# Transposing the attention probabilities by DMA instead of on TensorE, in seven of eight passes

## The chip, the cores and the metric

The kernel runs on one core of a Trainium2 chip. The metric is the time of one execution on the device in microseconds (us): before the change 660.83 us, the median of three runs (660.36 to 661.13). The engines of a core are named PE (TensorE, the matmuls; PEld is its weight loads), ACT (ScalarE), DVE (VectorE), POOL (GpSimd) and SP (SyncE, which here only issues DMAs). Each engine takes its own instructions strictly in the order in which they are written; between engines, semaphores order the work.

## The reference

```
xn = layernorm(x)                                  # x: 2 x 512 tokens x 512
q, k, v = xn @ wq.T, xn @ wk.T, xn @ wv.T          # 32 query heads, 8 key/value heads of 128
s = q k^T / sqrt(128), masked to j <= i and i - j < 64
p = softmax(s);  o = p v;  attn = o @ wo.T
logits = xn @ W_gate + b_gate; the two best of 8 experts of each token
y = mean over the two of relu(xn @ W_e[e] + b_e[e])
out = x + attn + y
```

All of it is 32-bit. The window of 64 keys means that 32 queries need 96 keys.

## The kernel before

The 32-bit products are made from halves: a value is split in a rounded part `hi` (written by ACT) and the rest `lo` (value minus `hi`, on DVE or POOL), and PE runs three matmuls for each product, hi by hi, hi by lo and lo by hi (`product`). The scores alone are whole 32-bit matmuls, which the profile shows as two instructions each.

After a part ahead of the loop (layer norm, transposed rows `xT`, all of V, the router) the kernel runs eight passes, one for each key/value head with its four query heads. In a pass a step `s` handles a unit: 128 tokens, that is four tiles of 32 queries by four heads (128 rows) by 96 keys. Eight units make a pass, and the pass has ten steps, since a unit is finished two steps after its scores. Beside the attention each pass computes ten items (the K and Q projections of the other half of the tokens and of the next pass, `item`), three tiles of expert rows (`expert`, steps 2, 4 and 7) and the output projection of each unit (`output_hi`, `output_lo`).

A unit goes through the engines as follows. PE makes the scores (L1262). DVE scales and masks them (L1015, L1017, L1021), and takes the row maxima (L1026). ACT takes the exponential in four instructions with the row sums (L745). DVE divides by the sums (L1048, L1050). PE transposes the four tiles of probabilities with the identity into the bank `p_pt` (L1273), ACT writes `pT_hi` (L732), DVE `pT_lo` (L1033), and PE multiplies with V, six matmuls of 256 columns into the bank `p_o` (`heads`, L1079). ACT then writes `oT_hi` (L771), DVE `oT_lo` (L1001), PE the output projection (L1217, L1223), and DVE adds it to `acc` (L984). `heads` of unit u stands on PE at the end of step u+1, its output projection in step u+2.

The order of the work is written out by hand: each engine has a loop over the steps (`a_step` on ACT, `a_pass` on the others), and tables say in which step an item, an expert tile or the joining of its rows is done (`ITEMS`, `JOIN_STEP`, `X_STEP`, `Y_STEP`). Weights come by DMA in chunks, issued by SP in one fixed order; ACT writes their `hi` (`hi`, L616) and POOL their `lo` (L482).

The rows of an expert tile are already transposed by DMA: SP issues a DMA transpose of 128 x 1024 16-bit words (`rows_transposed`, L318), which gives the low and the high half words of each value as separate planes, and ACT writes the two planes side by side into 32-bit words (`rows_joined`, two copies, L715 and L717). `rows_hi` (L722, L723) then brings them to PSUM and writes their `hi`, DVE's `rows_lo` (L990) their `lo`.

## Time and profile before

| what | value |
|---|---|
| median of three runs | 660.83 us |
| the profiled execution | 660.34 us, of which span 658.6 us |
| PE busy | 651.2 us (99%) |
| ACT, DVE, POOL busy | 387.3, 311.7, 300.5 us |
| granted TensorE clock, mean | 0.999 of full speed (2.4 GHz) |
| a pass in the middle (231.2 to 305.0) | 73.80 us, PE busy 73.80 |

An engine's busy time is the time in which an instruction of it runs; the idle time of an engine that is not the bound costs nothing. In the rows of the timeline a line gives the start in us from the beginning of the span, the duration in us, the engine, the line of the kernel, the operation, the tile written and the tiles read, the shape, how many instructions were merged, and in brackets how long the engine had been idle and which instruction released it. Instructions of one engine overlap a little, so the distance from one start to the next is what an instruction costs its engine.

### The profile page before, as it was taken

Reading aid. Unit: us, or ns where it says so; the run is one execution under the profiler, and the core shown is the slowest. Engines: PE = TensorE matmul, PEld = TensorE weight load, DVE = VectorE, ACT = ScalarE, POOL = GpSimd, SP = SyncE. Lnnn points to the kernel's source line nnn. Section 1 sums busy time; section 2 is a strip of 40 time slices with the busy share of each in tenths; the row PEclk is TensorE's granted clock in tenths of the full one; section 3 lists DMA queues with packets and bytes.
Section 4 is the critical chain, followed back from the end, with each engine's and each line's share of the span. In section 5 each row is a group of like instructions: output and inputs, shape, how many; then the busy total and the mean of one; then the engine's idle time right before and its main releaser. Section 6 shows DMA issues by size and latency. Waiting matters only on the chain.

```text
span 658.6 us, 11103 instructions
## 1 busy us (share of the span) xinstructions
PE 651.2 (99%) x3516; PEld 558.5 (85%) x3516; DVE 311.7 (47%) x628; ACT 387.3 (59%) x974; POOL 300.5 (46%) x279
## 2 busy tenths in 40 slices
PE   8999999999999999999999999999999999999997
PEld 8888878888888888888888888888888888888886
DVE  6746046532555246532555246532555246532564
ACT  4562288635883368635883368635883378635752
POOL 3172165721763265622763266622763166623624
PEclk9999999999999999999999999999999999999999
DMA  8766957516691468516681567516781568416534
GB/s 295 294 258 256 272 153 206 127 33 203 160 212 39 120 195 208 123 32 203 171 201 38 135 185 207 118 32 203 172 200 38 142 184 207 111 34 203 113 94 178
DMA packets 89155, 104.60 MB, mean 159 GB/s; under 512 B 30129, under 2 KB 60849, under 8 KB 89137
## 3 DMA queue, kind: packets, MB, share of 16 engines
q1 hardware_dynamic: 83360, 89.96, 46.4%
q0 software_dynamic: 5776, 14.42, 11.2%
q8 instruction: 9, 0.15, 0.1%
q14 instruction: 10, 0.07, 0.0%
HBM read 77.09 MB, written 21.23 MB: 149 GB/s over the span
## 4 chain that ended last, share of the span: by engine, by line
PE 90%; issue 4%; DVE 1%; POOL 1%; DMA 1%; SPq 0%; ACT 0%; POOLq 0%; DVEq 0%
PE p_item L1079 30%; PE p_out L1217 17%; PE p_y L1079 9%; PE p_out L1223 9%; PE p_scores L1262 8%; PE p_o L1079 7%; PE p_item L1124 5%; PE p_pt L1273 4%; DMA stage<-in_wkv 1%; POOL w_e_lo L482 1%; PE p_scores L1162 1%; POOL w_o_lo L482 1%; DVE w_o_lo L816 0%; PE p_y L1217 0%; PE p_y L1173 0%
## 5 line engine op out<-in xcount | busy, mean ns | idle before, releaser
L482 POOL TENSOR_TENSOR w_e_lo<-stage,w_e_hi 128x1024 fp32r<-128x1024 f32 x46 | 114.1, 2600 | 128.0 <-ACT w_e_hi L616 127.9
L745 ACT ACTIVATE ring<-ring,nmax 128x96 f32<-128x96 f32 x256 | 93.0, 367 | 29.6 <-DVE nmax L1026 29.6
L1079 PE MATMUL p_item<-xT_hi,w_q_hi 128*128 128x512 f32 x256 | 103.8, 406 | 0.0
L1079 PE MATMUL p_item<-xT_hi,w_q_lo 128*128 128x512 f32 x256 | 100.2, 391 | 0.0
L1217 PE MATMUL p_out<-w_o_hi,oT_hi 128*128 128x512 f32 x252 | 99.2, 394 | 0.9 <-POOL w_o_lo L482 0.9
L1079 PE MATMUL p_item<-xT_lo,w_q_hi 128*128 128x512 f32 x256 | 99.9, 390 | 0.0
L1217 PE MATMUL p_out<-w_o_lo,oT_hi 128*128 128x512 f32 x252 | 98.2, 390 | 0.0
L984 DVE TENSOR_TENSOR acc<-p_out,acc 128x512 f32<-128x512 f32 x63 | 43.3, 688 | 106.5 <-PE p_out L1223 106.5
L488 POOL TENSOR_TENSOR carry<-iota_e 128x1 f32<-128x1 f32 x69 | 17.4, 252 | 140.5 <-ACT y L768 115.5
L771 ACT CAST oT_hi<-p_o 128x512 fp32r<-128x512 f32 x64 | 37.3, 584 | 58.6 <-PE p_o L1079 58.6
L1223 PE MATMUL p_out<-w_o_hi,oT_lo 128*128 128x512 f32 x252 | 67.5, 389 | 0.0
L1262 PE MATMUL p_scores<-kT,qT 128*128 128x96 f32 x512 | 65.8, 271 | 0.0
L1262 PEld LDWEIGHTS p_scores<-kT,qT 128*128 128x128 f32 x512 | 63.9, 192 | 1.2
L732 ACT CAST pT_hi<-p_pt 128x512 fp32r<-128x512 f32 x64 | 37.7, 589 | 40.7 <-PE p_pt L1273 40.7
L1001 DVE TENSOR_TENSOR oT_lo<-p_o,oT_hi 128x512 fp32r<-128x512 f32 x64 | 44.2, 690 | 32.5 <-ACT oT_hi L771 29.5
L1079 PEld LDWEIGHTS p_item<-xT_hi,w_q_lo 128*128 128x128 f32 x256 | 48.1, 188 | 11.0
L626 ACT COPY qT<-p_item 128x512 f32<-128x512 f32 x64 | 37.1, 579 | 33.5 <-PE p_item L1079 33.5
L1033 DVE TENSOR_TENSOR pT_lo<-p_pt,pT_hi 128x512 fp32r<-128x512 f32 x64 | 44.0, 687 | 26.5 <-ACT pT_hi L732 26.5
L1217 PEld LDWEIGHTS p_out<-w_o_hi,oT_hi 128*128 128x128 f32 x252 | 47.3, 188 | 10.6 <-POOL w_o_lo L482 1.1
L1079 PE MATMUL p_o<-pT_hi,v 128*128 128x256 f32 x256 | 56.0, 282 | 0.0
L1223 PEld LDWEIGHTS p_out<-w_o_hi,oT_lo 128*128 128x128 f32 x252 | 47.2, 188 | 9.9
L1079 PEld LDWEIGHTS p_item<-xT_lo,w_q_hi 128*128 128x128 f32 x256 | 48.3, 189 | 8.5
(179 smaller groups left out, 1342.2 us busy)
## 6 DMA issues: line engine op xcount, KB each, us to landing
stage<-in_we SPq DMA_DIRECT2D x46, 512.0 KB, 4.7
stage<-in_wq SPq DMA_DIRECT2D x16, 512.0 KB, 5.4
v<-v_rows SPq DMA_DIRECT2D x32, 256.0 KB, 3.3
stage<-in_wo SPq DMA_DIRECT2D x16, 512.0 KB, 7.1
be_b<-in_be SPq DMA_DIRECT2D x23, 256.0 KB, 4.0
v_rows<-qT SPq DMA_DIRECT2D x16, 256.0 KB, 2.1
v_rows<-v_low SPq DMA_DIRECT2D x16, 256.0 KB, 2.7
v<-v_rows SPq DMA_DIRECT2D x32, 128.0 KB, 3.3
```

Of the source, the lines that this page charges most:

```text
L482: nc.gpsimd.tensor_tensor(lo_ap, staged(name), F(hi_ap), ALU.subtract).then_inc(w_split, 1)
L626: nc.scalar.copy(qT[:, b, :, n, :], src[:, :].rearrange("p (j q) -> p j q", j=NQ)).then_inc(item_out, 1)
L732: nc.scalar.copy(pT[0][:, :, :, :].rearrange("p j h q -> p (j h q)"), p_pt[:, :]).then_inc(pt_hi, 1)
L745: e = nc.scalar.activation(pr[:, s % 2, c, :], pr[:, s % 2, c, :], ACT.Exp, bias=nmax[:, s % 2, c:c + 1], scale=1.0, accum_out=rsum[:, s % ...
L771: nc.scalar.copy(oT[0][:, :, :].rearrange("p h (c q) -> p c h q", c=4), p_o[:, :].rearrange("p (c h q) -> p c h q", c=4, h=HG)).then_inc(o ...
L984: nc.vector.tensor_tensor(acc[:, u, :], src[:, :], acc[:, u, :], ALU.add).then_inc(out_acc, 1)
L1001: nc.vector.tensor_tensor(oT[1][:, :, :].rearrange("p h (c q) -> p c h q", c=4), p_o[:, :].rearrange("p (c h q) -> p c h q", c=4, h=HG), F ...
L1033: nc.vector.tensor_tensor(pT[1][:, :, :, :].rearrange("p j h q -> p (j h q)"), p_pt[:, :], F(pT[0])[:, :, :, :].rearrange("p j h q -> p (j ...
L1079: ins = nc.tensor.matmul(out_ap, a, b, start=(n == 1), stop=(n == 3 * len(terms)))
L1217: nc.tensor.matmul(output_bank(u, last)[:, :], oT[0][:, h, :], w_o[n][:, h, :], start=(h + n == 0), stop=False)
L1223: ins = nc.tensor.matmul(output_bank(u, last)[:, :], oT[1][:, h, :], w_o[0][:, h, :], start=False, stop=(h == HG - 1))
L1262: ins = nc.tensor.matmul(p_scores[:, c, 0, 0:KW], qT[:, b, 4 * t + c, :, :], kT[:, b, keys], start=True, stop=True, skip_group_check=True)
```

## The change

In the first seven passes the probabilities no longer go through PE to be transposed. DVE writes the divided probabilities to PSUM and from there, in two copies, to a buffer in SBUF in which the low and the high half words of each value stand in separate planes (`p_planes`); SP issues a DMA transpose of that buffer (`p_transposed`); ACT puts the two transposed planes together to whole 32-bit words (`p_joined`, two copies) and takes the place of the copy `pT_hi`; `pT_lo` is dropped. V is kept whole instead of in two halves, and `heads` multiplies whole 32-bit operands: two matmuls, shown as four instructions, instead of six. `heads` of unit u moves from step u+1 to step u+2, its output projection to step u+3, so that a pass has eleven steps; the items of the tables move by a step in places. The last pass keeps the transposes on PE, with whole `pT` and V. SP's loop over the passes is written out.

```diff
+LONG = T + 3
-ITEMS = {0: [(1, 0), (1, 1)], 1: [(1, 2), (1, 3)], 3: [(1, 4)],
-         5: [(2, 0)], 6: [(2, 1)], 8: [(2, 2), (2, 3)], 9: [(2, 4)]}
-ITEM_AHEAD = (0, 1, 8)
+ITEMS = {0: [(1, 0), (1, 1)], 1: [(1, 2), (1, 3)], 2: [(1, 4)],
+         5: [(2, 0)], 6: [(2, 1)], 8: [(2, 2)], 9: [(2, 3)], 10: [(2, 4)]}
+ITEM_AHEAD = (0, 1)
...
+            def p_transposed(g, u):
+
+                n = g * T + u
+                sp.wait_ge(p_split, 2 * (n + 1))
+                if n >= 2:
+                    sp.wait_ge(pt_out, FREE + n - 1)
+                sp.dma_start(pT_planes[n % 2][:, :, :], p_planes[n % 2][:, :, :, :].rearrange("p h j n -> p (h j n)"),
+                             transpose=True).then_inc(p_turned[n % 2], 16)
...
+            def p_joined(g, u):
+
+                b = u % 2
+                act.wait_ge(p_turned[b], P_FREE + g * (8 * T) + 16 * (u // 2 + 1))
+                act.wait_ge(o_mm, unit(g, u))
+                joined = pT[:, :, :, :].rearrange("p j h q -> p (j h q)").bitcast(u16).rearrange("p (a c h) -> p a c h", a=4, h=2)
+                nc.scalar.copy(joined[:, :, :, 0], pT_planes[b][:, 0:4, :]).then_inc(pt_low, 1)
+                act.wait_ge(pt_low, g * T + u + 1)
+                nc.scalar.copy(joined[:, :, :, 1], pT_planes[b][:, 4:8, :]).then_inc(pt_out, 1)
...
-                if 1 <= s <= T:
-                    act.wait_ge(pt_mm, unit(g, s))
-                    nc.scalar.copy(pT[0][:, :, :, :].rearrange("p j h q -> p (j h q)"),
-                                   p_pt[:, :]).then_inc(pt_hi, 1)
...
-                if s == 4 and not last:
+                if s == 4:
                     for name in FIRST[1:]:
                         hi(name, arrived(g, name))
+                if 2 <= s <= T + 1:
+                    p_joined(g, s - 2)
+                if tile_at(JOIN_STEP, s, last) is not None:
+                    rows_joined(g, JOIN_STEP[s], last)
...
+                        nc.vector.tensor_tensor(p_whole.rearrange("p (c n) -> p c n", c=4), pr[:, s % 2, :, :], over(rinv, 4, KW),
+                                                ALU.mult).then_inc(p_norm, 1)
+                        dve.wait_ge(p_norm, unit(g, s + 1))
+                        dve.wait_ge(p_turned[s % 2], P_FREE + g * (8 * T) + 16 * (s // 2))
+                        parts = p_whole.bitcast(u16).rearrange("p (j i n h) -> p i h j n", j=2, i=2, h=2)
+                        for i, at in enumerate((0, KS)):
+                            nc.vector.tensor_copy(p_planes[s % 2][:, :, :, at:at + KW], parts[:, i, :, :, :]).then_inc(p_split, 1)
...
-                pe.wait_ge(pt_lo, unit(g, u + 1))
+                pe.wait_ge(pt_out, unit(g, u + 1))
                 pe.wait_ge(o_lo, unit(g, u))
                 if t == 0:
-                    pe.wait_ge(v_in[b], 96 * (g + 1))
+                    pe.wait_ge(v_in[b], 48 * (g + 1))
                 for jj in range(2):
-                    ins = product(p_o[:, jj * 256:(jj + 1) * 256],
-                                  [(cut(v, A, b, t, jj, A), cut(pT, A, jj, A, A))])
+                    ins = nc.tensor.matmul(p_o[:, jj * 256:(jj + 1) * 256], v[:, b, t, jj, :], pT[:, jj, :, :], start=True, stop=True)
...
+                    if s >= 3:
+                        output_hi(g, s - 3, last)
+                        output_lo(g, s - 3, last)
+                    if 2 <= s <= T + 1:
+                        heads(g, s - 2)
```

Two places of the program show how the instructions now stand.

On ACT, step 2 of a pass before: `pT_hi` of unit 1 stands first, ahead of the exponential of unit 2, and the instruction before `oT_hi` is the activation of the expert tile.

```order
L732 CAST pT_hi<-p_pt 128x512 [waits pt_mm]
L743 REGISTER_ALU
L745 ACTIVATE ring,rsum<-ring,nmax 128x96 [waits s_max]
L745 ACTIVATE ring,rsum<-ring,nmax 128x96 x3
L713 ISA
L715 COPY planes<-planes 128x512 [waits xt_in]
L716 ISA
L717 COPY planes<-planes 128x512 [waits x_low]
L767 REGISTER_ALU [waits y_bias]
L768 ACTIVATE y<-p_y 128x512 [waits y_added]
L771 CAST oT_hi<-p_o 128x4x4x32 [waits o_mm]
```

The same step of ACT in the changed kernel, from the exponential of unit 2 (L777) to `oT_hi` of unit 0 (L805); L755 and L757 are `p_joined` of unit 0, L739 and L741 `rows_joined`, L650 the copy of an item.

```order
L777 ACTIVATE ring,rsum<-ring,nmax 128x96 [waits s_max]
L777 ACTIVATE ring,rsum<-ring,nmax 128x96 x3
L645 REGISTER_ALU
L650 COPY qT<-p_item 128x16x32 [waits item_mm]
L752 ISA
L755 COPY pT<-pT_planes 128x512 [waits o_mm,p_turned0]
L757 COPY pT<-pT_planes 128x512 [waits pt_low]
L739 COPY planes<-planes 128x512 [waits xt_in]
L740 REGISTER_ALU
L741 COPY planes<-planes 128x512 [waits x_low]
L802 ACTIVATE y<-p_y 128x512 [waits y_added,y_bias]
L805 CAST oT_hi<-p_o 128x4x4x32 [waits o_mm]
```

What `heads` waits for moved from ahead of the exponential and of the item's copy to behind both.

On DVE, from the end of step 2 into step 3 before: `oT_lo` of unit 1, then the scores of unit 3 and their maxima, then `pT_lo` of unit 2.

```order
L1001 TENSOR_TENSOR oT_lo<-p_o,oT_hi 128x4x4x32 [waits o_hi]
L1010 REGISTER_ALU
L1021 SCALAR_TENSOR_TENSOR ring<-p_scores,mask 128x4x96 [waits pt_mm,s_mm]
L1026 TENSOR_REDUCE nmax<-ring 128x4 [waits s_read]
L1033 TENSOR_TENSOR pT_lo<-p_pt,pT_hi 128x512 [waits pt_hi]
L1048 RECIPROCAL p_pt<-rsum 128x4 [waits p_exp,pt_lo]
L1050 TENSOR_TENSOR ring<-ring,p_pt 128x4x96 [waits p_inv]
```

The same place of DVE in the changed kernel: `oT_lo` of unit 0 (L1063), the scores of unit 3 (L1084), their maxima (L1087), and after the exponential the division (L1096) and the two copies into planes (L1102).

```order
L1063 TENSOR_TENSOR oT_lo<-p_o,oT_hi 128x4x4x32 [waits o_hi]
L1074 REGISTER_ALU
L1084 SCALAR_TENSOR_TENSOR ring<-p_scores,mask 128x4x96 [waits s_mm]
L1087 TENSOR_REDUCE nmax<-ring 128x4 [waits s_read]
L1094 RECIPROCAL p_scores<-rsum 128x4 [waits p_exp]
L1096 TENSOR_TENSOR p_pt<-ring,p_scores 128x384 [waits p_inv]
L1102 COPY p_planes<-p_pt 128x4x96 [waits p_turned1,p_norm]
L1102 COPY p_planes<-p_pt 128x4x96
```

The scores of a step still stand behind the `oT_lo` of the step before; `pT_lo` is gone, and the copies into planes have come in behind the division.

## Rows read from the trace of the kernel before

**Rows 1.** The page: busy time by engine, and the granted clock by slice.
```profile
PE 651.2 (99%) x3516; PEld 558.5 (85%) x3516; DVE 311.7 (47%) x628; ACT 387.3 (59%) x974; POOL 300.5 (46%) x279
...
PEclk9999999999999999999999999999999999999999
```

**Rows 2.** Busy time by window: window, its length, engines, granted clock, DMA share, GB/s.
```profile
231.20:305.00 73.80, 73.80 (x398) 63.42 (x397) 33.95 (x64) 45.19 (x116) 35.00 (x29) 1.00 0.56 144
...
78.28:153.85 75.57, 74.26 (x397) 63.37 (x397) 33.34 (x63) 49.87 (x122) 35.02 (x29) 1.00 0.55 142
```

**Rows 3.** Timeline of PE, two stretches of one pass.
```profile
241.37 1.03 PE L1262 MATMUL p_scores<-kT,qT 128*128 128x96 f32 x8
242.18 0.47 PE L1079 MATMUL p_y<-w_e_hi,xgT_hi 128*128 128x512 f32 x1
...
255.74 0.28 PE L1079 MATMUL p_o<-pT_hi,v 128*128 128x256 f32 x1
...
256.45 1.03 PE L1262 MATMUL p_scores<-kT,qT 128*128 128x96 f32 x8
...
257.67 0.48 PE L1079 MATMUL p_y<-w_e_hi,xgT_hi 128*128 128x512 f32 x1
257.99 0.39 PE L1079 MATMUL p_y<-w_e_lo,xgT_hi 128*128 128x512 f32 x1
...
260.51 0.39 PE L1217 MATMUL p_out<-w_o_hi,oT_hi 128*128 128x512 f32 x1
```

**Rows 4.** Chain of waits, ahead of the loop: start, length, what.
```profile
45.09 1.75 PE p_y L1173 x16
```

**Rows 5.** Timeline of ACT, the same pass.
```profile
247.60 0.76 ACT L715 COPY planes<-planes 128x512 uint16<-128x512 uint16 x1
...
249.79 0.58 ACT L771 CAST oT_hi<-p_o 128x512 fp32r<-128x512 f32 x1
...
256.65 0.58 ACT L771 CAST oT_hi<-p_o 128x512 fp32r<-128x512 f32 x1 [0.95 <-PE p_o L1079]
...
259.11 0.38 ACT L745 ACTIVATE ring<-ring,nmax 128x96 f32<-128x96 f32 x1 [0.57 <-DVE nmax L1026]
...
260.56 1.98 ACT L616 CAST w_q_hi<-stage 128x1024 fp32r<-128x1024 f32 x2
262.44 0.58 ACT L768 ACTIVATE y<-p_y 128x512 f32<-128x512 f32 x1
...
268.45 0.56 ACT L624 COPY kT<-p_item 128x512 f32<-128x512 f32 x1
268.92 0.77 ACT L715 COPY planes<-planes 128x512 uint16<-128x512 uint16 x1
...
270.52 0.59 ACT L722 COPY p_y<-planes 128x512 f32<-128x512 f32 x1
...
271.64 0.58 ACT L771 CAST oT_hi<-p_o 128x512 fp32r<-128x512 f32 x1
```

**Rows 6.** Timeline of DVE, the same pass.
```profile
257.27 0.69 DVE L1001 TENSOR_TENSOR oT_lo<-p_o,oT_hi 128x512 fp32r<-128x512 f32 x1 [0.25 <-ACT oT_hi L771]
...
258.52 0.55 DVE L1026 TENSOR_REDUCE nmax<-ring 128x4 f32<-128x384 f32 x1
...
264.76 0.69 DVE L1001 TENSOR_TENSOR oT_lo<-p_o,oT_hi 128x512 fp32r<-128x512 f32 x1 [0.64 <-ACT oT_hi L771]
265.37 0.55 DVE L1021 SCALAR_TENSOR_TENSOR ring<-p_scores,mask 128x384 f32<-128x384 f32 x1
265.95 0.55 DVE L1026 TENSOR_REDUCE nmax<-ring 128x4 f32<-128x384 f32 x1
...
272.90 0.68 DVE L1001 TENSOR_TENSOR oT_lo<-p_o,oT_hi 128x512 fp32r<-128x512 f32 x1
```

**Rows 7.** DMA transposes of `planes`: issue on SP (ns min/median/max), landing, one alone.
```profile
L318 SPq DMA_TRANSPOSE planes<-ring x23: 1231/1279/2222, 77.5 to 610.0; - x23
...
DMA to landing us min/median/max: 2.0/5.7/8.3
...
planes<-ring SPq DMA_TRANSPOSE x1, 3.2
```

More of the change, by code:

```diff
@@ L397, in a_pass @@
                     sp.dma_start(slot_of(name), att[name](g)).then_inc(w_in[SLOT[name]], 16)
+                if not last:
+                    p_transposed(g, 0)
                 e = expert_of(g, 1)
@@ L403, in a_pass @@
                 rows_transposed(1)
+                if not last:
+                    p_transposed(g, 1)
                 expert_bias(g, 1, e)
@@ L430, in _ @@
             rows_transposed(0)
-            with sp.Fori(0, G - 1) as g:
+            for g in range(G - 1):
                 a_pass(g, False)
@@ new lines, in a_step @@
+                if tile_at(Y_STEP, s, last) is not None:
+                    c = Y_STEP[s]
+                    act.wait_ge(y_bias, tile(g, c) + 1)
+                    act.wait_ge(y_added, 16 * NZ + g * (16 * MP) + 16 * c)
+                    nc.scalar.activation(y[:, :], p_y[:, :], ACT.Relu, scale=0.5).then_inc(y_relu, 1)
+                if 2 <= s <= T + 1:
+                    act.wait_ge(o_mm, unit(g, s - 1))
+                    nc.scalar.copy(oT[0][:, :, :].rearrange("p h (c q) -> p c h q", c=4),
+                                   p_o[:, :].rearrange("p (c h q) -> p c h q", c=4, h=HG)).then_inc(o_hi, 1)
@@ new lines, in a_step @@
+                if s in (2, 4) and tile_at(Y_STEP, {2: 4, 4: 7}[s], last) is not None:
+                    act.wait_ge(y_mm, tile(g, s // 2))
+                    for name in (f"e{s // 2}a", f"e{s // 2}b"):
+                        hi(name, arrived(g, name, last))
+                if s == 3:
+                    act.wait_ge(item_mm, nth(g, 1, 1))
+                    hi("k", arrived(g, "k"))
+                if s == T + 1:
+                    rows_joined(g + 1, 0, False)
+                if s > T + 1:
+                    rows_hi(g + 1, 0)
@@ new lines, in last_step @@
+            def last_step(g, s):
+                last = True
+                mine = items_in(s, last)
+                ahead = int(s in OUT_AHEAD)
+                for half, i in mine[:ahead]:
+                    item(g, half, i)
+                if 1 <= s <= T:
+                    act.wait_ge(pt_mm, FREE + s)
+                    nc.scalar.copy(pT[:, :, :, :].rearrange("p j h q -> p (j h q)"), p_pt[:, :]).then_inc(pt_out, 1)
+                if s == 1:
+                    act.wait_ge(out_mm, unit(g, 0))
+                    for name in ("o0", "o1"):
+                        hi(name, arrived(g, name, last))
+                if s < T:
+                    act.wait_ge(s_max, unit(g, s + 1))
+                    for c in range(4):
+                        e = nc.scalar.activation(pr[:, s % 2, c, :], pr[:, s % 2, c, :], ACT.Exp,
+                                                 bias=nmax[:, s % 2, c:c + 1], scale=1.0,
+                                                 accum_out=rsum[:, s % 2, c:c + 1])
+                    e.then_inc(p_exp, 1)
+                if s == 0:
+                    act.wait_ge(y_mm, tile(g, 0))
+                    hi("e0a", arrived(g, "e0a", last))
+                for half, i in mine[ahead:]:
+                    item(g, half, i)
+                if s == 0:
+                    hi("e0b", arrived(g, "e0b", last))
@@ L977, in _ @@
             nc.vector.memset(pr_zero, 0.0)
+            for b in range(2):
+                nc.vector.memset(p_planes[b][:, :, :, KW:KS], 0)
             def add_out(g, u, last):
@@ L1007, in a_pass, with last_pass @@
+            def last_pass(g):
+                last = True
                 for s in range(STEPS):
@@ L1044, in a_pass @@
                     if s < T:
-                        dve.wait_ge(pt_lo, unit(g, s))
                         dve.wait_ge(p_exp, unit(g, s + 1))
```

235 lines of the change are left out of this document (140 added, 95 removed).

## The prediction

> **What bounds the kernel now.** I read the page's busy times first: PE is busy 99% of the span, at a granted clock of full speed in every slice, and ACT only 59% [rows 1]. Then the busy times by window: a pass in the middle takes 73.80 us and PE is busy for all of it, ACT for 45.19; the first pass takes 75.57, of which PE is busy 74.26 [rows 2]. So PE's own work sets the time, and a change that takes work from PE should pay, as long as nothing else becomes late. Whether it does is not in the shares; it is in the order in which each engine takes its work. So last I read the timelines of PE, ACT and DVE over one pass, start to start [rows 3, 5, 6], and followed one unit through the new order.
>
> **PE's own work.** From the scores to the next 512-column product takes 0.81 us without the transposes between (241.37 to 242.18) and 1.22 with them (256.45 to 257.67) [rows 3]: the four transposes cost 0.41 a unit, and go. The six matmuls of `heads` take 0.71 (255.74 to 256.45). The four instructions that replace them are whole 32-bit with 256 columns, which the trace does not show. From below: sixteen whole 32-bit instructions of 8 columns took 1.75, so one costs at least 0.109 [rows 4], four 0.44. From above: eight of 96 columns take 0.81, 0.10 each, and if all of that were columns, 256 of them would be 0.27, four 1.08. Between these lies the row of a 512-column matmul, 0.229 (257.99 to 260.51 is eleven of them), which is 256 columns taken twice by each instruction; I take that, 0.92 for four. The Trainium skill, page "FP8 and Floating Point Precision", section "TensorE Precision Notes", says that a true FP32 product needs four passes through the array; by that it would be four times 256 columns, an estimate of 0.92 too, which no run here shows yet.
>
> So a unit on PE costs 0.41 less and 0.21 more, a pass of eight 1.6 less: 72.2. If PE stayed the bound, that would be the gain.
>
> **The new chain.** PE executes `heads` of unit u at the end of step u+2, and there it waits for `p_joined` of unit u on ACT. On ACT this now stands behind the exponential of step u+2, and that waits for DVE's maxima, which wait behind `oT_lo` of unit u-1, which waits for `oT_hi` on ACT, which waits for `heads` of unit u-1. So from one `heads` to the next there is a closed chain through three engines. In the kernel before, the exponential was not in it. Its links, start to start:
> - `heads` 0.92, and 0.20 until ACT starts on its result (PE's next instruction 256.45, ACT 256.65) [rows 3, 5]: 1.12
> - `oT_hi` to `oT_lo`, 256.65 to 257.27 [rows 5, 6]: 0.62
> - `oT_lo` to the scores, 264.76 to 265.37: 0.61; scores to maxima, to 265.95: 0.58 [rows 6]
> - maxima to the exponential, 258.52 to 259.11: 0.59 [rows 5, 6]
> - the four exponentials, 259.11 to 260.56: 1.45 [rows 5]
> - `p_joined`, two copies of the form of `rows_joined`, 268.92 to 270.52: 1.60 [rows 5]
>
> Together 6.57 us. PE's work between two `heads` is 0.92 + 0.81 + two blocks of twelve matmuls (2.83 behind 32-bit work, 257.67 to 260.51 [rows 3], and 2.75): 7.31 in a full step. So the bare chain just fits. But ACT has other work in it, and one step of PE is short:
> - Step 2: PE's last block ahead of `heads` is item (1, 4), and ACT must copy it (0.20 until it starts, 0.47 for the copy, 268.45 to 268.92 [rows 5]) before `p_joined` 1.60. PE waits 2.27.
> - Into step 3: between `p_joined` and `oT_hi` ACT has `rows_joined` and the expert's activation, 247.60 to 249.79, 2.19 instead of 1.12 [rows 5]: the chain is 7.64. Step 3 has no item and no expert: 0.92 + 0.81 + 2.83 = 4.56. PE waits 3.08.
> - Into step 4: `rows_hi` before `oT_hi` costs 1.12 (270.52 to 271.64), no more than the wait. But DVE then has `rows_lo` and `add_out` ahead of `oT_lo`, 271.64 to 272.90, 1.26 instead of 0.62 [rows 5, 6], and ACT has the two chunks of Q weights between the exponential and `p_joined`, 260.56 to 262.44, 1.88 [rows 5]: 6.57 + 0.64 + 1.88 = 9.09. PE waits 1.78.
> - Into step 5: the item's copy, 7.04 against 7.31: none.
> - Into step 6: `rows_joined` and `rows_hi`, 268.92 to 271.64, 2.72 instead of 1.12; DVE's 0.64 again; an item's copy 0.47: 9.28. PE waits 1.97.
> - Steps 7 to 10: the chain without extras, or no exponential any more: none.
>
> The waits are 9.1 us a pass, so a pass takes 72.2 + 9.1 = 81.3, 7.5 more than 73.8.
>
> **What I cost at nothing, and its cover.** The two copies into planes on DVE, 0.55 each by the reduction of the same shape [rows 6], start when the exponential ends; `p_joined`, `heads` and `oT_hi` run meanwhile (1.60 + 1.12 + 0.62 = 3.34 until DVE's next link). The dropped `pT_lo` and the V halves ahead of the loop were on DVE beside a full PE. The DMA transposes: SP's issue is 1.28 each [rows 7] on an engine that only issues. One alone lands in 3.2 [rows 7]; eight a pass, even if each held all DMA engines that long, are 25.6 of 73.8 us, 35% on a share of 56% [rows 2]. Between a unit's exponential and its `p_joined` lie two steps, at the least 4.56 + 7.31 = 11.9; less the division and copies (under 1.7) and the issue, 8.9 are left for the landing, which takes 5.7 in the middle and 8.3 at most [rows 7]. Behind SP's wait for the planes stand the weight loads of the second half of the pass; each is needed a step or more later, and without that cover PE would wait for POOL's `lo`.
>
> **The sum.** Six middle passes at 7.5: 45.0. The first from 75.57 to 81.3: 5.7. The last keeps its transposes and pays 0.21 a unit: 1.7. Together 52.4 on the profiled execution's 660.3 (span 658.6), which lies 0.5 under the median of the runs: 713 us. With `heads` at 0.44 the steps in which PE still binds (five a pass) and the last pass shorten by 0.48 each time: 692. At 1.08 they lengthen by 0.16: 720. An error of 0.2 in each of the three long chains is 4 more. The forecast's own range is 690 to 724.
>
> **Rivals.**
> - PE stays the bound, and the gain comes: 1.6 in each of seven passes, the first pass's 1.8 of waiting gone, 1.7 lost in the last: 649 us, faster. For it: PE is busy 99%, and ACT, with eight joins of 1.60 for eight copies of about a third, would have some 54 us of work in 72. It decides from the point where the chain is shorter than PE's work in every step; in step 3 it would have to be under 4.56 instead of 7.64. Chance 0.06.
> - The transposes land late. For it: they queue behind chunks of 512 KB, and 8.3 is near the 8.9 that are left. Three us later in the shortest stretch of each pass, on top of the chain: 21 more, 734. The Trainium skill, page "VectorE: DVE Perf Modes", section "Rules for kernel authors", would transpose 128x128 on TensorE where PSUM can take it and by the crossbar DMA only otherwise; that speaks against this change. The trace agrees on the latency (0.41 against 5.7), but a latency inside the two steps costs nothing. Chance 0.08.
> - The granted clock falls after PE's waits from 2.4 to 1.2 GHz. Every slice before shows full speed [rows 1], and none has PE idle for 2 us at once, so nothing here excludes it. One block of 2.75 at half speed after one wait a pass: 19 more, 732; after all four: 790. Chance 0.06.
>
> **How the numbers follow.** Forecast 713 with chance 0.80. The range 690 to 738 takes in its own range, late transposes and one slow block a pass. A difference under 0.2% (1.3 us) could not be told from none. Slower: the forecast and the last two rivals, 0.94. Of the first rival 0.05 is faster; 0.01, where waits and gain cancel, is the same.
>
> **What would show it.** In the profile after: passes of about 81 us with PE idle about 9 in each, in four places, each released by ACT's second join copy; ACT's exponential waiting for DVE's maxima in steps 3, 4 and 6, and DVE's `oT_lo` for ACT. The four instructions of `heads` 0.23 apart. The join copies starting without a wait for DMA. The forecast is wrong if PE stays at 99%, if ACT's joins wait for the transposes, or if the clock row shows less than full speed.

## The result, and the profile after

The changed kernel takes 706.53 us (705.79 to 708.0, four runs), the kernel before 660.72 in the same comparison: 1.070 times as long, 95% interval 1.068 to 1.072. The forecast was 713. The profiled execution has a span of 704.4 us, 45.8 more than before.

The page, the rows that answer to [rows 1]:

```profile
PE 651.5 (92%) x3164; PEld 542.3 (77%) x3164; DVE 317.9 (45%) x662; ACT 438.1 (62%) x1030; POOL 299.4 (43%) x279
...
PE   8999988999899988999899987999899997999997
...
PEclk9999999999999999999999999999999999999999
```

PE is as long busy as before, but in a span that is 46 us longer. The waits (who waited, for whom; total, times, longest) say where it stands idle:

```profile
ACT ring L777 <- DVE nmax L1087: 69.8, 36, 2.5
DVE oT_lo L1063 <- ACT oT_hi L805: 62.4, 42, 3.9
...
PE p_o L1341 <- ACT pT L757: 45.3, 28, 3.1
```

Within the seven passes PE waits almost only in one place, `heads` (L1341), for one instruction, the second join copy (L757), 28 times; beside it stand two waits of 0.4 for `oT_hi`. The two rows above it are the other links of the closed chain: ACT's exponential waits for DVE's maxima, DVE's `oT_lo` for ACT. No row has ACT waiting for a DMA transpose. On the timeline of PE, one pass:

```profile
260.65 2.07 PE L1341 MATMUL p_o<-pT,v 128*128 128x256 f32 x4 [2.20 <-ACT pT L757]
262.52 1.73 PE L1370 MATMUL p_scores<-kT,qT 128*128 128x96 f32 x8
...
268.52 1.13 PE L1341 MATMUL p_o<-pT,v 128*128 128x256 f32 x4 [1.50 <-ACT pT L757]
...
277.52 1.13 PE L1341 MATMUL p_o<-pT,v 128*128 128x256 f32 x4 [1.51 <-ACT pT L757]
...
284.87 1.02 PE L1341 MATMUL p_o<-pT,v 128*128 128x256 f32 x4
285.73 1.03 PE L1370 MATMUL p_scores<-kT,qT 128*128 128x96 f32 x8
...
293.69 1.13 PE L1341 MATMUL p_o<-pT,v 128*128 128x256 f32 x4 [1.42 <-ACT pT L757]
...
301.04 1.02 PE L1341 MATMUL p_o<-pT,v 128*128 128x256 f32 x4
```

These are steps 2 to 7: waits in steps 2, 3, 4 and 6, none in 5 and 7, the four places that were forecast. From start to start the steps take 7.87, 9.00, 7.35, 8.82 and 7.35 us. The five passes from 180.47 to 582.37 average 80.38 us, against 73.80 before [rows 2].

In step 3 the chain through DVE is not alone. In a pass with full clock ACT is busy without a break from `heads` to `heads`, since two chunks of weights stand between `oT_hi` and the exponential:

```profile
424.00 2.02 ACT L640 CAST w_e_hi<-stage 128x1024 fp32r<-128x1024 f32 x2
425.92 0.38 ACT L777 ACTIVATE ring<-ring,nmax 128x96 f32<-128x96 f32 x1
```

The exponential starts without a wait, 1.92 us after the first chunk, and DVE's maxima (425.33, 0.55 long) end 0.04 ahead of it: ACT's own order and the links through DVE take equally long there, and no run separates them.

One thing was not forecast. The four instructions of `heads` in the first row take 1.87 us (260.65 to 262.52), those of step 5 only 0.86 (284.87 to 285.73). The windows show why (length, engines, granted clock, DMA share, GB/s):

```profile
260.20:261.20 1.00, 0.55 (x1) 0.50 (x2) 0.00 (x0) 0.97 (x3) 0.00 (x0) 0.68 0.31 113
261.20:262.20 1.00, 1.00 (x4) 0.78 (x3) 0.00 (x0) 1.00 (x2) 0.00 (x0) 0.50 0.74 159
262.20:263.20 1.00, 1.00 (x6) 0.91 (x5) 0.00 (x0) 0.63 (x2) 0.58 (x2) 0.50 1.23 171
263.20:264.20 1.00, 1.00 (x7) 1.00 (x7) 0.69 (x1) 1.00 (x3) 1.00 (x1) 0.61 1.08 254
264.20:265.20 1.00, 1.00 (x6) 0.82 (x5) 0.89 (x2) 1.00 (x2) 1.00 (x2) 1.00 0.99 324
```

After PE's wait of 2.20 us the granted clock is at its lower level, 1.2 GHz, for some 3 us, then full again. This happens in five of the seven passes, in the first of them after a wait of 3.14; in the fifth and the seventh the same wait of 2.20 us leaves the clock full. The page's clock row shows nine in every slice all the same: a slice is 17.6 us, and a tenth of it disappears in the rounding.

### The profile page after: what moved, and what is told of

Read it like the earlier page. It is cut to its first block, busy times and chain, and to the rows that moved or that the text cites. A ratio compares the mean times of both kernels' runs of the same rounds, so it can differ in the third digit from the quotient of the medians.

```text
span 704.4 us, 10104 instructions
## 1 busy us (share of the span) xinstructions
PE 651.5 (92%) x3164; PEld 542.3 (77%) x3164; DVE 317.9 (45%) x662; ACT 438.1 (62%) x1030; POOL 299.4 (43%) x279
## 4 chain that ended last, share of the span: by engine, by line
PE 64%; ACT 23%; DVE 7%; issue 5%; POOL 1%; DMA 0%; ACTq 0%; DVEq 0%
PE p_item L1186 25%; PE p_out L1324 9%; PE p_o L1341 6%; PE p_y L1186 6%; PE p_item L1231 6%; ACT ring L777 5%; PE p_out L1330 4%; PE p_scores L1370 4%; ACT pT L755 3%; ACT w_e_hi L640 3%; ACT pT L757 3%; ACT w_q_hi L640 2%; DVE nmax L1087 1%; DVE oT_lo L1063 1%; ACT xgT_hi L747 1%
## 5 line engine op out<-in xcount | busy, mean ns | idle before, releaser
L777 ACT ACTIVATE ring<-ring,nmax 128x96 f32<-128x96 f32 x224 | 81.3, 364 | 70.0 <-DVE nmax L1087 69.8
L1341 PE MATMUL p_o<-pT,v 128*128 128x256 f32 x256 | 70.3, 398 | 45.3 <-ACT pT L757 45.3
L1186 PE MATMUL p_item<-xT_hi,w_q_hi 128*128 128x512 f32 x256 | 106.7, 417 | 0.0
L1324 PE MATMUL p_out<-w_o_hi,oT_hi 128*128 128x512 f32 x252 | 101.3, 402 | 0.8 <-ACT oT_hi L805 0.7
L1341 PEld LDWEIGHTS p_o<-pT,v 128*128 128x128 f32 x256 | 46.8, 191 | 63.5 <-ACT pT L757 37.9
L1063 DVE TENSOR_TENSOR oT_lo<-p_o,oT_hi 128x512 fp32r<-128x512 f32 x64 | 44.1, 689 | 67.9 <-ACT oT_hi L805 62.4
L650 ACT COPY qT<-p_item 128x512 f32<-128x512 f32 x64 | 37.1, 580 | 57.8 <-PE p_item L1186 57.8
L1370 PEld LDWEIGHTS p_scores<-kT,qT 128*128 128x128 f32 x448 | 62.2, 201 | 3.8
L1370 PE MATMUL p_scores<-kT,qT 128*128 128x96 f32 x448 | 60.9, 282 | 0.0
L1102 DVE COPY p_planes<-p_pt 128x384 uint16<-128x384 uint16 x112 | 57.2, 552 | 4.4
L805 ACT CAST oT_hi<-p_o 128x512 fp32r<-128x512 f32 x56 | 32.7, 584 | 38.3 <-PE p_o L1341 38.3
L1324 PEld LDWEIGHTS p_out<-w_o_lo,oT_hi 128*128 128x128 f32 x252 | 48.5, 192 | 9.7
```

What stands on the lines that cost most here:

```text
L650: nc.scalar.copy(qT[:, b, :, n, :], src[:, :].rearrange("p (j q) -> p j q", j=NQ)).then_inc(item_out, 1)
L777: e = nc.scalar.activation(pr[:, s % 2, c, :], pr[:, s % 2, c, :], ACT.Exp, bias=nmax[:, s % 2, c:c + 1], scale=1.0, accum_out=rsum[:, s % ...
L1063: nc.vector.tensor_tensor(oT[1][:, :, :].rearrange("p h (c q) -> p c h q", c=4), p_o[:, :].rearrange("p (c h q) -> p c h q", c=4, h=HG), F ...
L1102: nc.vector.tensor_copy(p_planes[s % 2][:, :, :, at:at + KW], parts[:, i, :, :, :]).then_inc(p_split, 1)
L1186: ins = nc.tensor.matmul(out_ap, a, b, start=(n == 1), stop=(n == 3 * len(terms)))
L1324: nc.tensor.matmul(output_bank(u, last)[:, :], oT[0][:, h, :], w_o[n][:, h, :], start=(h + n == 0), stop=False)
```

## Experiments

The theory was the closed chain: the second join stands behind the exponential, which waits through DVE for the result of the `heads` before. The rivals were late DMA transposes, the clock, the price of whole products, and joins that are too much work for ACT.

**The transposes.** Each DMA transpose is issued twice, so that the one that is used comes later.

```diff
+                sp.dma_start(again[:, :, :], p_planes[n % 2][:, :, :, :].rearrange("p h j n -> p (h j n)"),
+                             transpose=True).then_inc(turned_again, 16)
                 sp.dma_start(pT_planes[n % 2][:, :, :], p_planes[n % 2][:, :, :, :].rearrange("p h j n -> p (h j n)"),
```

> The changed kernel, with each transposition by DMA issued twice, first into a buffer that nobody reads, then into the one that the join reads: the planes arrive one issue (1.24 us) and, if the transfers of one queue stand behind each other, one transfer (about 3 us) later. If the transposes lie inside the two steps that they are given, as ACT's rows without a wait for them say, nothing changes: 705 to 708 us. If their landing sets the joins, each of the four units a pass at which PE waits gets 1.2 to 4 us later: 740 or more.

706.50 us (705.18 to 708.64), no change. The landing of the transposes in the changed kernel, from the issue:

```profile
DMA to landing us min/median/max: 3.0/3.1/5.8
```

Later planes cost nothing here: late transposes are out as the cause.

**The clock.** Transposes that nobody reads fill PE's wait in step 2.

```diff
+                    if s == 2:
+                        pe.wait_ge(item_out, nth(g, 1, 4))
+                        for _ in range(20):
+                            nc.tensor.transpose(p_item[0][:, 0:P], ident[:, :], ident[:, :])
```

> The changed kernel, with twenty 128-column transposes on PE (into a bank that is free there, read by nobody) in step 2 of each pass ahead of the product with V, where PE waits for 2.2 us. They fill the wait and don't lengthen it by much. If the chain through ACT and DVE sets the time and the half clock behind that wait is hidden by the longer wait into step 3, the time changes by 0 to -4 us: 702 to 707, and the slices show full clock. If the half clock is itself what the pass pays for, the product and the scores behind it get 1.5 us faster and the whole 7 passes some 10 us: about 696. If PE's extra work lengthens the step, 708 to 714.

705.79 us (704.89 to 706.7), within the spread of the changed kernel. The mean granted clock is 1.00, and step 2 to step 3 takes 7.08 us in all seven passes, where the changed kernel has 7.08 to 7.87. The wait into step 3 takes up what the faster clock gives: the chain through ACT runs meanwhile, as the first row and the last show.

```profile
341.29 1.12 PE L1341 MATMUL p_o<-pT,v 128*128 128x256 f32 x4
...
348.37 1.13 PE L1341 MATMUL p_o<-pT,v 128*128 128x256 f32 x4 [1.75 <-ACT pT L757]
```

Over the seven passes of the changed kernel the surplus over 7.08 adds up to 1.6 us (0.56, 0.01, 0.79, 0.11, 0.01, 0.14, 0): that is an estimate of what the clock costs it, too little to show in the medians.

**The price of whole products.** The kernel before, with whole products alone.

```diff
-                    ins = product(p_o[:, jj * 256:(jj + 1) * 256],
-                                  [(cut(v, A, b, t, jj, A), cut(pT, A, jj, A, A))])
+                    ins = nc.tensor.matmul(p_o[:, jj * 256:(jj + 1) * 256], F(v[0])[:, b, t, jj, :], F(pT[0])[:, jj, :, :],
+                                           start=True, stop=True)
```

> The kernel before, with its transposes on PE and its order as they were; only the product of probabilities and V is two whole 32-bit instructions of 256 columns per head pair's half instead of six reduced ones (two in place of three for each of the two halves counted as four passes; it reads the high halves alone, so the low halves are left out of this product). The price of whole products by itself: if one of them costs what the changed kernel's rows show, 0.86 to 0.97 a unit against 0.71, the 64 units cost 10 to 17 more, 671 to 678 us, with PE still busy 99%. If the price is hidden or nil, 661. If whole products lower the granted clock by themselves, the slices show it and the time is well above 680.

669.07 us (668.56 to 670.02) against 660.50: 8.57 for 64 units, 0.134 each, less than the 0.21 of the forecast. The timeline of this kernel:

```profile
251.19 1.02 PE L1234 MATMUL p_o<-pT_hi,v 128*128 128x256 f32 x4
252.05 1.03 PE L1262 MATMUL p_scores<-kT,qT 128*128 128x96 f32 x8
```

`heads` is 0.86 from start to start, four instructions 0.215 apart, against 0.71 for the six before [rows 3]. The forecast's 0.92 is nearer to that than either of its bounds, 0.44 and 1.08. The Trainium skill (page "FP8 and Floating Point Precision", section "TensorE Precision Notes") gives a true FP32 product four passes through the array; the estimate of 0.92 from four times 256 columns fits the trace to 0.06.

**The chain, one link at a time.** First the join goes ahead of the copies of items.

```diff
+                if 2 <= s <= T + 1:
+                    p_joined(g, s - 2)
                 for half, i in mine[ahead:]:
                     item(g, half, i)
...
-                if 2 <= s <= T + 1:
-                    p_joined(g, s - 2)
```

> The changed kernel, in which the join stays behind the exponential but goes ahead of the copies of items. If the closed chain is right link by link, this takes out what the item copies put into it: in step 2 the wait for the last item's copy and join (2.20 in the changed kernel's profile), in step 6 the copy of 0.47. The chain with the exponential is left in steps 3 and 4 (waits of about 1.75 and 1.5). Seven passes at 2.2 to 2.7 less: 688 to 692 us. If the chain catches up elsewhere (the result's copy in step 2 still has the item's copy, two copies of gathered rows and the expert's activation ahead of it), less is won: 692 to 702. If DMA were what the joins wait for, nothing: 706.

693.68 us (692.89 to 694.63), 12.8 less than the changed kernel. PE, in one pass:

```profile
333.95 1.13 PE L1341 MATMUL p_o<-pT,v 128*128 128x256 f32 x4
337.08 0.47 PE L1324 MATMUL p_out<-w_o_hi,oT_hi 128*128 128x512 f32 x1 [1.14 <-ACT oT_hi L805]
341.80 1.13 PE L1341 MATMUL p_o<-pT,v 128*128 128x256 f32 x4 [1.74 <-ACT pT L757]
```

The wait in step 2 is gone (the stretch up to it is 25.67 instead of 27.85) and the one in step 6 is shorter by 0.46; but the step after takes 7.86 instead of 7.08, since `oT_hi` now has the item's copy ahead of it and PE waits for that. It is the second of the three expectations: the links are right, and part of the gain moves to the next wait.

Then the two chunks of Q weights in step 4 go behind the join.

```diff
+                if 2 <= s <= T + 1:
+                    p_joined(g, s - 2)
                 if s == 4:
                     for name in FIRST[1:]:
                         hi(name, arrived(g, name))
-                if 2 <= s <= T + 1:
-                    p_joined(g, s - 2)
```

> The changed kernel, in which the two chunks of Q weights of step 4 (1.88 us on ACT) go behind the join of that step instead of ahead of it; the item copies go behind it too, except for the ones ahead of the exponential, so step 2's and step 6's joins are earlier as well. By the chain the wait of 1.5 in step 4 goes as the link 9.0 becomes 7.1 or 7.2, under PE's own 7.35, on top of what the join ahead of the item copies gives: 1.4 to 1.5 a pass, 10 us under that kernel, 678 to 684. If the two chunks then delay the copy of the result instead, by as much, the gain over that kernel is under 4 us.

This expectation describes the edit wrongly: only the Q chunks went behind the join, the item copies stayed ahead of it. So its sums, which stand on the kernel above, are too low by the 12.8 us that kernel gained. Measured: 701.72 us (701.47 to 702.98), 4.8 less than the changed kernel, where seven times 1.5 would be 10.

```profile
346.67 1.13 PE L1341 MATMUL p_o<-pT,v 128*128 128x256 f32 x4 [1.75 <-ACT pT L757]
354.01 1.02 PE L1341 MATMUL p_o<-pT,v 128*128 128x256 f32 x4
361.91 1.13 PE L1341 MATMUL p_o<-pT,v 128*128 128x256 f32 x4 [0.50 <-ACT pT L757]
370.97 1.13 PE L1341 MATMUL p_o<-pT,v 128*128 128x256 f32 x4 [1.57 <-ACT pT L757]
```

Step 4 falls to PE's own 7.34 (9.00 in the changed kernel), as the chain says; the chunks then delay `oT_hi` of that step, and steps 5 and 6 take 7.90 and 9.06 instead of 7.35 and 8.82. Half is given back.

**The chain opened.** The join stands first in ACT's step, ahead of the exponential.

```diff
+                if 2 <= s <= T + 1:
+                    p_joined(g, s - 2)
                 if joining and s == 1:
                     rows_joined(g, 0, last)
...
-                if 2 <= s <= T + 1:
-                    p_joined(g, s - 2)
```

> The two join copies of a unit stand at the start of ACT's step, ahead of the item copies and of the exponential, instead of behind them; nothing else is changed. If the waits come from the chain in which the exponential stands ahead of the join, that chain is open now: between the output product that it follows and the next one stand only the copy of the result, what ACT has behind it and the join, under 3.6 us in most steps and some 4.4 in step 3, so PE should wait there for under 1 us and a pass should take about 72.9 instead of 80.2: 652 us (645 to 657), faster than both kernels. If the transposes by DMA are what is late, the join now asks for them earlier and waits for them on ACT: the time stays at 700 or above, with ACT waiting for the DMA queue. If the joins are simply too much work for ACT, the order changes little: 695 to 706.

683.86 us (682.02 to 684.3), 22.7 less than the changed kernel but still 3.4% above the kernel before. None of the three numbers came true. PE, where it is idle:

```profile
331.96 0.47 PE L1324 MATMUL p_out<-w_o_hi,oT_hi 128*128 128x512 f32 x1 [1.42 <-ACT oT_hi L805]
...
335.25 1.13 PE L1341 MATMUL p_o<-pT,v 128*128 128x256 f32 x4 [0.29 <-ACT pT L757]
...
339.12 0.50 PE L1186 MATMUL p_y<-w_e_hi,xgT_hi 128*128 128x512 f32 x1 [1.87 <-DVE xgT_lo L1052]
...
346.32 1.02 PE L1341 MATMUL p_o<-pT,v 128*128 128x256 f32 x4
```

The chain is open: `heads` waits 0.3 once a pass, and steps 5, 6 and 7 run at PE's 7.25. ACT has the same work as in the changed kernel (busy 437.6 us for 438.1), so it was the order that cost the 22.7 us and not the amount of ACT's work. What I had left out are the other things that PE needs from ACT's order. In step 3 it has only the output product to do, which needs `oT_hi`, and that stands behind an item's copy, two copies of gathered rows and the expert's activation; and the expert of step 4 needs rows that ACT brings behind the exponential and the planes. The last two rows are 7.20 us apart, where twelve matmuls of the expert and twelve of the output take 5.6; in two passes that stretch is 5.57. So the clock is in it as well:

```profile
340.00:341.00 1.00, 1.00 (x5) 0.79 (x4) 0.97 (x4) 0.12 (x1) 0.00 (x0) 0.67 1.04 381
341.00:342.00 1.00, 1.00 (x4) 0.80 (x3) 0.38 (x1) 0.59 (x3) 0.00 (x0) 0.50 1.16 261
342.00:343.00 1.00, 1.00 (x4) 0.71 (x4) 0.01 (x1) 1.00 (x7) 0.00 (x0) 0.50 0.86 206
```

Transposes in those two waits test it:

```diff
+                    if s in (3, 4):
+                        pe.wait_ge(item_out, nth(g, 1, 4))
+                        for _ in range({3: 12, 4: 16}[s]):
+                            nc.tensor.transpose(p_item[0][:, 0:P], ident[:, :], ident[:, :])
```

> The kernel whose join stands first in the step, with twelve 128-column transposes on PE in step 3 and sixteen in step 4 of each pass, where its PE waits 1.42 us for the copy of the result and 1.87 for the gathered rows (read by nobody). They fill the waits and don't shorten them. In that kernel the stretch from the third to the fourth product with V takes 9.44 in two passes and 11.07 in the other five, and the granted clock is half in the long ones. If the half clock behind those two waits is what makes them long, all passes show 9.4 to 9.6 now and the time falls by some 8 to 10 us, to 673 to 677. If the long stretches have another cause (a late transfer, POOL), the time stays at 682 to 685.

677.52 us (676.66 to 678.49), 6.3 less. From step 3 to step 4 all seven passes now take 9.44 to 9.47; without the transposes four took 11.07 to 11.10, and two with like waits of PE 9.44 and 9.45, at full clock. (The first pass was not of that kind: of the five long ones expected there were four.) Here, with no longer wait behind it to take it up, the clock costs 1.63 us in a pass in which it falls; the same fall was nearly free in the changed kernel.

**Taking the new waits out.** Three orders were tried on top of the opened chain. The first:

```diff
+                if s == 2:
+                    act.wait_ge(y_mm, tile(g, 1))
+                    for name in ("e1a", "e1b"):
+                        hi(name, arrived(g, name, last))
...
+                if 2 <= s <= T + 1:
+                    act.wait_ge(o_mm, unit(g, s - 1))
+                    nc.scalar.copy(oT[0][:, :, :].rearrange("p h (c q) -> p c h q", c=4),
...
+                if tile_at(JOIN_LATE, s, last) is not None:
+                    rows_joined(g, JOIN_LATE[s], last)
...
-                    if s not in Y_AHEAD:
+                    if s not in Y_AHEAD and s != 4:
                         expert(g, s, last)
...
+                    if s == 4:
+                        expert(g, s, last)
```

> The join first in the step, and the two waits that it left in steps 3 and 4 taken out by order alone: on ACT the expert's weights e1 go to step 2 ahead of the last item's copy, the copy of the result goes ahead of the gathered rows and of the expert's activation, and the rows of the second tile are joined in step 3; DVE takes the rows' low halves behind those of the result; PE takes the output product of step 4 ahead of the expert; SP loads the first Q chunk a wait earlier. If PE's work alone is left, a pass takes 72.4 (the 75.99 of a pass without a clock drop, less its waits of 1.42, 0.30 and 1.87) to 73: against 73.80 in the middle passes and 75.57 in the first, with about 1.1 lost in the last, 648 to 655 us, faster than the kernel before. If the transposes by DMA or POOL's halves of the weights become late with the faster passes, a wait of 1 us or more stays in each pass: 656 to 668.

674.20 us (673.03 to 677.05). Waits of about 1 us stay, as in the second case of the expectation, and the time is beyond its range too:

```profile
333.23 0.50 PE L1329 MATMUL p_out<-w_o_hi,oT_hi 128*128 128x512 f32 x1 [1.02 <-DVE acc L1051]
...
347.16 1.13 PE L1346 MATMUL p_o<-pT,v 128*128 128x256 f32 x4 [0.95 <-ACT pT L758]
...
357.80 0.49 PE L1191 MATMUL p_y<-w_e_hi,xgT_hi 128*128 128x512 f32 x1 [1.40 <-POOL w_e_lo L507]
```

POOL's halves of e2 come late in step 7. What held them shows in POOL's rows:

```profile
351.01 0.19 POOL L513 TENSOR_TENSOR carry<-iota_e 128x1 f32<-128x1 f32 x1 [5.15 <-ACT planes L742]
...
352.93 4.74 POOL L507 TENSOR_TENSOR w_e_lo<-stage,w_e_hi 128x1024 fp32r<-128x1024 f32 x2
```

A gather stands ahead of them, and it waits 5.15 us for the rows that ACT joins in step 5. The second order puts the expert ahead of the output product again, but leaves that gather where it is:

```diff
+                if s == 3:
+                    rows_joined(g, 1, last)
+                    rows_hi(g, 1)
...
-                nc.scalar.copy(p_y[:, :], whole)
...
+                    if s in (3, 4):
+                        add_out(g, s - 3, last)
+                    if s in (1, 3):
+                        rows_lo(g, s, last)
```

> The join first in the step, and the order behind it chosen by what the reordered kernel's trace left: there PE waited each pass about 1.0 for DVE's accumulation ahead of the output product of step 4, 0.4 to 1.0 for the join in step 5 and 1.4 for POOL's low halves of the weights e2 in step 7, because the expert stood behind the output product. Here the expert is ahead of it again; the gathered rows are joined right behind the join of step 3, without the copy into PSUM (DVE subtracts from the joined rows themselves); the copy of the result goes ahead of Q chunks and activations; the accumulations of steps 3 and 4 go ahead of DVE's wait for the exponential. By the working of the chain, PE's waits are then at most 0.3 to 0.5 in step 4 and 0.3 in step 5, a pass 72.6 to 73.4, and the time 649 to 656 us, faster than the kernel before. If the joins of 1.6 are too much for ACT in steps 2 to 5 in any order, waits of 1 us or more show up there again: 660 to 672.

702.12 us (699.48 to 704.63), far slower, by neither mechanism expected. PE waits in two places in each pass:

```profile
PE p_y L1197 <- DVE xgT_lo L1057: 20.1, 8, 3.0
...
PE p_y L1197 <- POOL w_e_lo L506: 14.0, 7, 2.0
```

The second is the gather ahead of POOL's halves of e2, as above. For the first, DVE and POOL in step 3, and PE waiting:

```profile
341.29 3.68 DVE L1057 TENSOR_TENSOR xgT_lo<-planes,xgT_hi 128x512 fp32r<-128x512 f32 x1 [0.23 <-ACT xgT_hi L747]
```

```profile
339.17 5.24 POOL L506 TENSOR_TENSOR w_e_lo<-stage,w_e_hi 128x1024 fp32r<-128x1024 f32 x2
```

```profile
345.03 0.80 PE L1197 MATMUL p_y<-w_e_hi,xgT_hi 128*128 128x512 f32 x1 [2.98 <-DVE xgT_lo L1057]
```

The subtraction whose two operands lie in SBUF takes 3.68 us instead of 0.69, and ends at 344.97, 0.56 after POOL's halves (344.41). In the six passes in which PE waited 2.94 to 2.98 us for it, the granted clock was at 1.2 GHz for some 3 us afterwards, so the clock is in this loss as well. The third order brings the copy to PSUM back and lets POOL take weights ahead of its scatter and gather:

```diff
-                add(g, 0)
                 for name in ("e1a", "e1b"):
                     lo(name, split_count(g, name, last))
+                add(g, 0)
...
-                    gather(g + 1, 0)
                     for name in ("e2a", "e2b"):
                         lo(name, split_count(g, name, last))
+                    gather(g + 1, 0)
```

> The kernel before this one in the study lost 11 us per pass-pair to two new waits, which its trace names: DVE's subtraction of the gathered rows, from two operands in SBUF, took 3.68 us instead of 0.68 while POOL's 5.24 of weight halves ran, and ended 0.56 behind them; and the weights e2 came 2.0 us late, since POOL took a gather ahead of them that waits for ACT's rows of step 5. Here the joined rows are copied to PSUM again ahead of the subtraction, and POOL takes the halves of e1 ahead of its scatter of the first tile and those of e2 ahead of that gather. If these two were the waits, the stretch from the third to the fourth product with V falls from 12.0 to 7.3 to 8.1 and the one in step 7 from 9.45 to 7.25: 78.7 - 4.3 - 2.2 = 72.2 a pass, some 72 to 73, and 649 to 657 us, faster than the kernel before. If POOL is then late with something else (the scatter, the gather, Q's halves for the next pass), a wait moves to the end of the pass: 660 to 675.

("Per pass-pair" there is a slip: the waits cost some 6 us in each pass.) 654.28 us (653.88 to 655.36) against 660.50: 0.990 of the kernel before, interval 0.989 to 0.992, faster than both. The page, and the waits of PE:

```profile
PE 641.3 (98%) x3164; PEld 540.9 (83%) x3164; DVE 315.6 (48%) x662; ACT 437.6 (67%) x1030; POOL 299.7 (46%) x279
```

```profile
PE p_y L1197 <- DVE xgT_lo L1057: 3.4, 6, 0.9
PE p_out L1335 <- ACT oT_hi L803: 2.3, 1, 2.3
```

`heads` waits for no join any more. Five of the passes take 72.5 to 73.2 us, with 0.5 to 0.9 of waiting ahead of the expert in step 4, and the first keeps a wait of 2.3. The gain is work taken from PE, 9.9 us less busy than before, not less waiting: PE is idle 12.3 us of this span and 7.4 of the one before [rows 1]. What the new orders alone would give the kernel before was not tried; they could take away at most those 7.4 us.

**DVE beside POOL.** The same kernel, but DVE subtracts in SBUF again.

```diff
+                act.wait_ge(x_lo, tile(g, c))
...
-                nc.scalar.copy(p_y[:, :], whole)
...
-                    nc.vector.tensor_tensor(xgT[1][:, :, :].rearrange("p k c -> p (k c)"), p_y[:, :],
+                    nc.vector.tensor_tensor(xgT[1][:, :, :].rearrange("p k c -> p (k c)"), planes[1][:, :].bitcast(fp32),
```

> The fastest kernel so far (POOL's weight halves ahead of its scatter), in which ACT again doesn't copy the joined rows to PSUM and DVE subtracts from the joined rows in SBUF, as in the kernel where that took 3.68 us in step 3 beside POOL's weight halves. In step 3 POOL is done with the halves of e1 some 2 us ahead of that subtraction and rests behind its scatter. If what held DVE was POOL's work at the same time, the subtraction takes 0.7 here, the wait of 0.5 ahead of the expert goes, and a pass gets 0.5 shorter: 650 to 652 us. If two SBUF operands are slow by themselves, it takes 3 to 4 us in every pass and the time is 668 or more.

658.75 us (657.69 to 659.01), 4.5 more, in the range of neither; the one operation shows both cases (ns, fastest, median, slowest of two in one pass):

```profile
L1057 DVE TENSOR_TENSOR xgT_lo<-planes,xgT_hi x2: 691/1718/2746, 323.6 to 341.9; 128x512 fp32r<-128x512 f32 x2
```

```profile
338.72 5.35 POOL L506 TENSOR_TENSOR w_e_lo<-stage,w_e_hi 128x1024 fp32r<-128x1024 f32 x2
```

In step 3, where POOL has no halves to make, it takes 0.69 and the step gets 0.5 shorter, as expected. In step 5, at 341.9, it takes 2.75, and ends 0.56 behind POOL's halves of e2, which the expectation left out; PE's step 7 then takes 8.3 instead of 7.25. So it is POOL's work at the same time that holds it, not the two operands alone. Nor is it POOL's work alone: in the kernel of 654.28 us the subtraction of step 5, one operand in PSUM, took 0.69 (from 344.32) in the middle of POOL's halves (340.65 to 346.03). The Trainium skill (page "SBUF — State Buffer", section "Who interferes with whom") says that a VectorE instruction with two SBUF inputs contends with a GpSimd instruction that reads SBUF, and that which of the two blocks the other depends on the order of issue. The trace agrees: both long subtractions started while POOL was at work and ended 0.56 behind it.

**The room for the transposes.** The fastest kernel, transposes issued twice (the edit shown first).

> The fastest kernel so far, with each transposition by DMA issued twice, first into a buffer that nobody reads, so that the one that is used comes 1.24 us or more later. In this kernel the join stands first in the step, so the planes must land some 2 to 3 us earlier than in the changed kernel, and passes are 72.5 instead of 80.4. If the transposes still have room, 654 to 656 us. If they have used up the room that the step gives, ACT's joins wait for the DMA queue in the rows and the time rises by 1 to 2 us for each unit that is short, 660 or more.

665.67 us (665.38 to 667.8), 11.4 more. ACT now waits for the DMA queue:

```profile
ACT pT L761 <- DMA pT_planes<-p_planes: 9.1, 8, 1.8
...
ACT w_e_hi L646 <- DMA stage<-in_we: 3.7, 9, 1.1
```

At eight of the 56 joins, where the join comes first, there is less than an issue and a transfer of room left. Part of the loss comes with the load of weights that the doubled traffic delays (second row); the two were not separated.

## Why the prediction was right, and where it was not

- **What bounds it after.** Right in the main: a join behind the exponential, in a closed chain from `heads` to `heads` through three engines, with PE waiting for it in steps 2, 3, 4 and 6. That it is this order was shown by taking links out: two single links gave 12.8 and 4.8 us, opening it gave 22.7. Step 3 is the exception: the chain left out the two chunks of weights that ACT has there between `oT_hi` and the exponential (1.92 us). They take as long as the links through DVE, so at full clock ACT does not wait for the maxima there, though the forecast said that it would; that leaving them out did not change the time of the step is luck.
- **The waits per pass.** A pass was to become 7.5 us longer than before; it became 6.6 longer. Step 2 came as worked out (2.20 for 2.27), step 4 as well (9.00 for 9.09). Step 6 was 9.28 and is 8.82, step 3 was 7.64 and is 7.08 at full clock. The failing term is the same in both: I counted ACT's extra work (gathered rows, activation) from the start of `heads`, but it begins when the join ends. In the timeline of ACT of the changed kernel:

```profile
284.45 0.76 ACT L739 COPY planes<-planes 128x512 uint16<-128x512 uint16 x1
...
287.07 0.58 ACT L805 CAST oT_hi<-p_o 128x512 fp32r<-128x512 f32 x1
```

  In this pass, step 5 into 6, the extra work starts 0.42 ahead of `heads` (284.87), and `oT_hi` stands 2.20 behind it, not 2.72. In step 3 at full clock it is 1.65 instead of 2.19 (421.89 to 423.54). That is 0.5 in each of two links, and with the smaller price of `heads` in the last pass most of the 6.5 us by which the sum was too high.
- **`heads`.** 0.92 was forecast, 0.86 measured where PE does not wait ahead of it, 0.96 to 0.97 behind a wait.
- **PE's own work.** 72.2 a pass was forecast. In the kernel with the chain open one pass of 75.99 has waits of 1.42, 0.30 and 1.87: 72.4.
- **The transposes.** The median landing was 3.1 us, better than the 5.7 taken from [rows 7], and no join waited. As a rival they were rightly put low; the last experiment shows that this depends on where the join stands. The rule of the Trainium skill that was set against the change (page "VectorE: DVE Perf Modes", section "Rules for kernel authors": TensorE rather than the DMA, where PSUM can take the result) named the right result for the given order, though not through the latency of the transposes; in the last order that opens the chain the DMA was the faster way, 654.28 against 660.50, the other changes of order included.
- **The clock.** Given 0.06, priced at 19 us for a slow stretch a pass. The fall came, in five of seven passes, so the premise of a clock that stays full was wrong, and the sign named for it, the page's clock row, did not show it. But the price was wrong too: an estimated 1.6 us in all, since the next wait covers it; that the forecast of the time held is partly luck. Had the two been weighed together (a slow stretch ahead of a longer wait costs nothing), the forecast would have been the same.
- **PE stays the bound, 649 us.** It was ruled out by the order of ACT, rightly, for this order. With the third of the orders above the kernel reached 654, with the same joins on ACT, so the chain was a matter of order, not of the operations.

## What to carry to other kernels

When an operation with a long latency replaces one on the engine that bounds, follow one unit through the new order and look for a closed chain: here the DMA was never late, but the instruction that picks its result up stood behind an instruction that waited for the last result. Opening such a chain uncovers what waited in its shadow, so the next waits (the copy of the result, gathered rows, POOL's halves) have to be followed in the same way before a gain is promised. With the order settled, the move from PE to DMA was worth 1.0%, the changes of order included; in the order given it cost 7.0%.

## What the runs showed of the hardware

- PE's granted clock fell to 1.2 GHz for some 3 us after a single wait of 2.20 us in four passes of six of the changed kernel, and after each of six waits of 2.94 to 2.98 us in the second of the three orders. With the chain opened it fell in four of six passes after three waits close together, mostly 1.42, 0.29 and 1.87. With transposes in step 2, waits of 1.75, 1.50 and 1.41 us, 9.0 and 16.2 us apart, left it at 2.4 GHz. The page's clock row of the changed kernel shows none of it; windows of 1 us do.
- Where such a fall stands decides its price: 1.63 us in a pass where PE is the bound behind it, 0 to 0.8 where PE waits anyway.
- A subtraction on DVE of 0.69 us took 2.75 and 3.68 beside POOL's weight halves when both operands were in SBUF, and 0.69 beside them with one operand in PSUM. The copy to PSUM on ACT, 0.5 us each, which looks superfluous, buys that.
- A DMA transpose of 128 x 1024 16-bit words from SBUF to SBUF takes SP 1.24 us to issue in the median and lands 3.0 us after it at the least, 3.1 in the median of the changed kernel.
